# Other planned lengths, hand-over times and a scatter-first rule in the plan that orders a fused adaLN block with attention and MoE

## What was changed

Most planned lengths get other values. The time from the end of an operation to the start of one that waits for it is now given by the pair of engines. The inputs of the first sequence, the modulation, the bias table and the late weights each get a planned arrival, in place of one for the late weights. In the scheduler, a tile's first store (`back0`) isn't placed as long as a scatter that is ready would have to wait for it to land. The operations, their dependences, buffers and tiles are as before. The diff, cut; the parts left out change lengths in the same way.

```diff
@@ -99,8 +99,10 @@
 
 SPARE = 1
 CHAIN = ("f1", "c1", "b1", "f2", "c2", "b2", "h")
-HOP = {"pe": 0.25, "act": 0.08, "dve": 0.08, "pool": 0.08, "sp": 2.4}
-GAP = {"pe": 0.0, "act": -0.09, "dve": -0.08, "pool": 0.05, "sp": 0.1}
+ENGINES = ("pe", "act", "dve", "pool", "sp")
+HOP = {"pe": (0.15, 0.21, 0.21, 0.235, 0.34), "act": (0.145, 0.034, 0.033, 0.275, 0.2), "dve": (0.147, 0.034, 0.0, 0.086, 0.03),
+       "pool": (0.146, 0.034, 0.105, 0.1, 0.03), "sp": (2.2, 2.0, 2.0, 2.2, 0.1)}
+GAP = {"pe": 0.0, "act": -0.11, "dve": -0.083, "pool": 0.05, "sp": 0.1}
 
 
...
@@ -151,11 +153,11 @@
     def f1(self, i):
         if i > 2:
             self.op(("x", i, "load"), "sp", 0.4, [("b1", i - 3, "x1")])
-        last = self.op(("f1", i, "centre"), "pe", 0.54, ([("x", i, "load")] if i > 2 else []) + ([("f1", i - 1, "xn")] if i else []), ONE)
-        last = self.chain("f1", i, last, ("ss", "dve", 0.75), ("root.n1", "pool", 0.95))
+        last = self.op(("f1", i, "centre"), "pe", 0.547, ([("x", i, "load")] if i > 2 else [("w", 0, "x")]) + ([("f1", i - 1, "xn")] if i else []), ONE)
+        last = self.chain("f1", i, last, ("ss", "dve", 0.775), ("root.n1", "pool", 1.025))
         last = self.op(("f1", i, "xn"), "act", 0.62, [last] + ([("f1", i - 1, "turn")] if i else []), (), "mine")
-        last = self.op(("f1", i, "turn"), "pe", 0.28, [last] + self.before("f1", i), ONE)
-        last = self.op(("f1", i, "aff"), "act", 0.56, [last] + ([("c1", i - 2, "v")] if i > 1 else []), (), "mine")
+        last = self.op(("f1", i, "turn"), "pe", 0.274, [last] + self.before("f1", i), ONE)
+        last = self.op(("f1", i, "aff"), "act", 0.564, [last, ("w", 0, "mod")] + ([("c1", i - 2, "v")] if i > 1 else []), (), "mine")
         last = self.chain("f1", i, last, ("qk", "pe", 0.9, ONE))
...
-        self.op((job, i, "vz"), "act", 0.5 if a == 1 else 0.8, [(job, i, "v")], (), X)
+        self.op((job, i, "vz"), "act", 0.445 if a == 1 else 0.925, [(job, i, "v")], (), X)
         last = self.op((job, i, "begin"), None, 0.0, ([(job, i - 1, "qmax")] if i else []) + [(front, i, "end")])
         for t, (qt, gs) in enumerate(SCORES[a]):
-            last = self.op((job, i, "s%d" % t), "pe", 0.44 if a == 1 or len(gs) > 1 else 0.33, [last], TWO, mode=1)
-            self.op((job, i, "m%d" % t), "dve", 1.15 if len(gs) == 1 else 1.2, [last], (), (job, i, "s%d" % t))
-        last = self.op((job, i, "mx"), "dve", 0.6, [(job, i, "m%d" % t) for t in range(len(SCORES[a]))])
-        last = self.op((job, i, "mxrows"), "pe", 0.48, [last], ONE)
-        self.op((job, i, "clear"), "pool", 0.2, [last])
-        last = self.op((job, i, "qmax"), "dve", 0.7, [last], (), (job, i, "mxrows"))
+            last = self.op((job, i, "s%d" % t), "pe", 0.444 if a == 1 or len(gs) > 1 else 0.336, [last, ("w", 0, "bias")], TWO, mode=1)
+            self.op((job, i, "m%d" % t), "dve", 1.216, [last], (), (job, i, "s%d" % t))
+        last = self.op((job, i, "mx"), "dve", 0.565, [(job, i, "m%d" % t) for t in range(len(SCORES[a]))])
+        last = self.op((job, i, "mxrows"), "pe", 0.444, [last], ONE)
+        self.op((job, i, "clear"), "pool", 0.153, [last])
+        last = self.op((job, i, "qmax"), "dve", 0.685, [last], (), (job, i, "mxrows"))
         pe = self.op((job, i, "weights"), None, 0.0, [last] + self.before(job, i))
         for sid in WEIGHTS[a]:
             k = int(sid[1:])
             if sid[0] == "e":
                 pe = self.op((job, i, sid), "pe", 0.44 if a == 1 or len(PAIRS[a][k][1]) > 1 or not PAIRS[a][k][0] else 0.33, [pe], TWO, mode=1)
-                self.op((job, i, "x%d" % k), "act", 1.05, [pe] + ([(job, i, "c%d" % (k - 2))] if k > 1 else []), (), (job, i, sid))
+                self.op((job, i, "x%d" % k), "act", 1.023, [pe] + ([(job, i, "c%d" % (k - 2))] if k > 1 else []), (), (job, i, sid))
             else:
-                pe = self.op((job, i, sid), "pe", 0.45, [pe, (job, i, "x%d" % k)] + ([(job, i, "vz")] if not k else []),
+                pe = self.op((job, i, sid), "pe", 0.474, [pe, (job, i, "x%d" % k)] + ([(job, i, "vz")] if not k else []),
                              (X,) if not k else (), mode=2)
         self.op((job, i, "end"), None, 0.0, [pe])
...
     def h(self, i):
-        last = self.op(("h", i, "tok"), "pe", 0.8, [("b2", i, "end")] + self.before("h", i), ONE)
-        last = self.op(("h", i, "rows"), "act", 0.40, [last] + ([("h", i - 2, "end")] if i > 1 else []))
-        last = self.op(("h", i, "top"), "dve", 1.5, [last], (), "mine")
-        twice = self.op(("h", i, "twice"), "pool", 0.9, [last])
-        self.op(("h", i, "gap"), "act", 0.25, [last])
-        self.op(("h", i, "both"), "pool", 1.3, [last])
-        self.op(("h", i, "comb"), "dve", 0.5, [("h", i, "gap")])
-        self.op(("h", i, "resid"), "pool", 1.4, [("b2", i, "end")])
+        last = self.op(("h", i, "tok"), "pe", 0.59, [("b2", i, "end")] + self.before("h", i), ONE)
+        last = self.op(("h", i, "rows"), "act", 0.384, [last] + ([("h", i - 2, "end")] if i > 1 else []))
+        last = self.op(("h", i, "top"), "dve", 1.897, [last], (), "mine")
+        twice = self.op(("h", i, "twice"), "pool", 0.718, [last])
+        self.op(("h", i, "gap"), "act", 0.203, [last])
+        self.op(("h", i, "both"), "pool", 0.481, [last])
+        self.op(("h", i, "comb"), "dve", 0.556, [("h", i, "gap")])
+        self.op(("h", i, "resid"), "pool", 1.752, [("b2", i, "end")])
         self.op(("h", i, "kept"), "sp", 0.4, [("h", i, "resid")])
-        rank = self.op(("h", i, "rank"), "pe", 0.3, [("h", i, "both"), ("h", i, "comb")], ONE)
-        last = self.op(("h", i, "slot"), "dve", 1.0 if i + 1 not in [e for _, e in PARTS] else 3.0, [rank], (), "mine")
+        rank = self.op(("h", i, "rank"), "pe", 0.14, [("h", i, "both"), ("h", i, "comb")], ONE)
+        last = self.op(("h", i, "slot"), "dve", 0.69 if i + 1 not in [e for _, e in PARTS] else 3.0, [rank], (), "mine")
         for q in range(2 * KT):
-            last = self.op(("h", i, "scatter%d" % q), "pool", 1.2, [last, twice] + ([("h", i - 1, "scatter3")] if i and not q else []))
+            last = self.op(("h", i, "scatter%d" % q), "pool", 0.98, [last, twice] + ([("h", i - 1, "scatter3")] if i and not q else []))
         self.op(("h", i, "end"), None, 2.0, [last])
 
     def weights(self):
         last = ("f1", 0, "root.n1")
-        for n, us in enumerate((2.8, 6.0, 2.8, 6.0, 1.5)):
+        for n, us in enumerate((2.75, 6.03, 2.75, 6.03, 2.1)):
             last = self.op(("w", 0, n), "pool", us, [last, ("w", 0, "load")])
 
     def moe(self):
...
-                load = self.op(key + ("sp",), "sp", 1.0, after + ([("moe", of[done - 1], "sp")] if done else []))
-                self.op(key + ("pe",), "pe", 0.24, before + [load], ONE)
-                self.op(key + ("to",), "dve", 0.12, [load] + ([("moe", KIND["dn"][done - 4], "landed")] if done > 3 else []))
-                self.op(key + ("act",), "act", 0.6, [key + ("pe",)] + ([("moe", KIND["gu"][HC * (done - 1) - 1], "pe")]
+                load = self.op(key + ("sp",), "sp", 0.4, after + ([("moe", of[done - 1], "sp")] if done else []))
...
-                last = self.op(key + ("act",), "act", 0.42, [key + ("pe",)] + ([("moe", of[done - 2], "landed")] if done > 1 else []),
+                last = self.op(key + ("act",), "act", 0.383, [key + ("pe",)] + ([("moe", of[done - 2], "landed")] if done > 1 else []),
                                (), "mine")
-                last = self.op(key + ("back0",), "pool", 1.2, [last, ("moe", KIND["tr"][done], "to")]
+                last = self.op(key + ("back0",), "pool", 0.96, [last, ("moe", KIND["tr"][done], "to")]
                                + ([("moe", of[done - 1], "back1")] if done else []))
-                last = self.op(key + ("back1",), "pool", 1.2, [last])
+                last = self.op(key + ("back1",), "pool", 0.96, [last])
                 self.op(key + ("landed",), None, 2.0, [last])
...
 
-        eng = self.ops[a][0]
-        return 0.0 if eng is None or eng == "pe" == self.ops[n][0] else HOP[eng]
+        eng, to = self.ops[a][0], self.ops[n][0]
+        return 0.0 if eng is None or eng == "pe" == to else HOP[eng][ENGINES.index(to or "act")]
 
     def run(self):
...
@@ -334,7 +336,7 @@
 
         def step(key):
             eng, us = self.ops[key][0:2]
-            return us + HOP[eng] if eng else us
+            return us + HOP[eng][1] if eng else us
 
         open_ = dict(waits)
...
@@ -354,6 +356,7 @@
 
         while ready:
             best = None
+            waiting = min((t for k, t in ready.items() if rowwise(k) == "scatter"), default=math.inf)
             for k, t in ready.items():
                 eng, us, _, take, _, _ = self.ops[k]
                 if eng is None:
@@ -378,6 +381,8 @@
                 t = max(t, clock[eng])
                 if rowwise(k):
                     t = max(t, landed["scatter"], landed["back"] if rowwise(k) == "scatter" else 0.0)
```

(54 more changed lines are left out.)

## The program it belongs to

```python
mod = (silu(c) @ wmod).reshape(16, 6, 1, 128)       # sa, ca, ga, sb, cb, gb; |ga|, |gb| at least 0.25
h = layernorm(x) * (1 + ca) + sa
x = x + ga * attention_with_position_bias(h)        # softmax(q k / sqrt(8) + bias) v, Wo
h = layernorm(x) * (1 + cb) + sb
x = x + gb * ffn_block(h)

def ffn_block(x):
    h = x + causal_attention_with_rope(rmsnorm(x, g1))
    return h + moe(rmsnorm(h, g2))

def moe(x):                                         # 8 experts, hidden 384
    topw, topi = top_k(softmax(x @ w_router), 2)    # weights divided by their sum
    eo = [silu(x @ wg[e]) * (x @ wu[e]) @ wd[e] for e in experts]
    return sum of eo over the two chosen experts, with topw
```

## Where the time went without the edit

| | |
|---|---|
| median of 3 runs | 931.41 us (925.42 to 933.26) |
| profiled execution | 929.0 us, span 926.9 us, mean granted clock 0.972 |
| TensorE matmul busy | 804.8 us, 87% of the span |
| VectorE, ScalarE, GpSimd busy | 617.2, 535.9 and 318.1 us |
| filler matmuls | 132, 42.2 us busy |
| chain of waits, by engine | TensorE 45%, VectorE 23%, issue 12% |

### Profiler output for the unedited kernel

How to read it: one execution, slowest core, us unless ns; L and a number is a source line. 1 busy time by engine, 2 the same in 40 slices (tenths; PEclk the granted TensorE clock), 3 DMA queues, 4 the chain that set the end, 5 groups by cost and what they waited for, 6 DMA issues and landing times.

```text
span 926.9 us, 36245 instructions
## 1 busy us (share of the span) xinstructions
PE 804.8 (87%) x15170; PEld 489.6 (53%) x15170; DVE 617.2 (67%) x1534; ACT 535.9 (58%) x942; POOL 318.1 (34%) x449
## 2 busy tenths in 40 slices
PE   5879899999989989988988899988899898839895
PEld 3334445545544554554444655656465675628792
DVE  2565676886778586568766867668584784617772
ACT  3436576767866857675547565854548464315552
POOL 2342103322231432433332212245323644614441
PEclk9989899999999999999999999999999999969997
DMA  7997600000000000000001000011100111114624
GB/s 164 370 324 245 208 3 24 17 17 18 20 22 12 25 6 17 25 20 14 20 20 42 25 26 26 8 31 48 37 23 20 46 31 51 41 54 144 175 76 128
DMA packets 50574, 60.77 MB, mean 66 GB/s; under 512 B 6000, under 2 KB 36976, under 8 KB 50032
## 3 DMA queue, kind: packets, MB, share of 16 engines
q1 hardware_dynamic: 35152, 27.06, 10.3%
q10 hardware_dynamic: 10272, 21.14, 7.1%
q0 software_dynamic: 4992, 10.27, 3.3%
HBM read 22.79 MB, written 35.65 MB: 63 GB/s over the span
## 4 chain that ended last, share of the span: by engine, by line
PE 45%; DVE 23%; issue 12%; ACT 6%; DMA 5%; POOL 5%; another core or an unknown queue 2%; SPq 0%; POOLq 0%; DVEq 0%; ACTq 0%
DVE row_max L1354 14%; PE ps L957 9%; PE ps L817 7%; PE ps L784 6%; POOL eo_rows L1671 4%; PE ps L795 3%; PE ps L831 2%; PE ps L1041 2%; PE ps L840 2%; DMA slot_rows<-rows,slots 2%; PE ps L823 2%; ACT probs L1193 2%; DVE ctx_tok L1373 1%; PE ps L1033 1%
## 5 line engine op out<-in xcount | busy, mean ns | idle before, releaser
L1354 DVE TENSOR_REDUCE row_max<-ps 128x4 f32<-128x1024 f32 (+1 forms) x256 | 267.9, 1075 | 92.9 <-PE ps L795 58.6
L1193 ACT ACTIVATE probs<-ps 128x1024 f32<-128x1024 f32 x128 | 130.8, 1027 | 82.0 <-PE ps L817 74.1
L1671 POOL DMA_INDIRECT eo_rows<-eo_t,to_t x92 | 90.0, 979 | 110.2 <-ACT eo_t L1234 87.4
L784 PE MATMUL ps<-bias_t,ch 64*32 64x512 f16 x2048 | 108.8, 391 | 18.3 <-DVE row_max L1354 9.2
L1193 ACT ACTIVATE stage<-ps 128x1024 f32<-128x1024 f32 x96 | 97.3, 1029 | 30.7 <-PE ps L823 22.9
L1657 POOL DMA_INDIRECT slot_rows<-rows,slots x64 | 64.8, 1012 | 106.3 <-DMA slot_rows<-rows,slots 63.8
L1033 PE MATMUL ps<-xT_t,wgu_hi 128*128 128x256 f16 x276 | 76.4, 277 | 11.1 <-ACT xT_t L1220 4.5
L1228 ACT ACTIVATE gate_t<-ps 128x256 f32<-128x256 f32 x138 | 51.8, 384 | 57.4 <-PE ps L1035 49.8
L1506 DVE SCALAR_TENSOR_TENSOR gate_s<-gate_t,ps 128x256 f32<-128x256 f32 x138 | 57.2, 414 | 40.5 <-ACT gate_t L1228 35.9
L957 PE MATMUL ps<-probs,v_pad 128*32 128x256 f32 x1024 | 82.8, 393 | 1.4 <-ACT probs L1193 1.1
L1035 PE MATMUL ps<-xT_t,wgu_lo 128*128 128x256 f16 x276 | 76.0, 275 | 0.2 <-issue 0.2
(11 more groups left out here) (166 smaller groups left out, 1540.7 us busy)
## 6 DMA issues: line engine op xcount, KB each, us to landing
slot_rows<-eo_g ACTq DMA_DIRECT2D x1, 12642.0 KB, 51.3
slot_rows<-eo_g ACTq DMA_DIRECT2D x1, 7998.0 KB, 27.0
x_t<-slot_rows SPq DMA_DIRECT2D x46, 129.0 KB
eo_g<-eo_rows SPq DMA_DIRECT2D x16, 256.0 KB
xT<-in_x SPq DMA_DIRECT2D x16, 128.0 KB, 2.1
kept<-resid SPq DMA_DIRECT2D x16, 128.0 KB
resid_b<-kept SPq DMA_DIRECT2D x16, 128.0 KB, 2.3
out_dram<-outT SPq DMA_DIRECT2D x16, 128.0 KB
```

The source lines that it names most:

```text
L784: eng.matmul(ps[HR * c:HR * (c + 1), two[r], :].rearrange("p (j s) -> p j s", j=2), csth("flip")[half, :], bias_t[half, way, 2 * g:2 * g + ...
L1193: eng.activation(probs[a][:, 2 * (k % 2):2 * (k % 2) + 2, :], both_of("c%d" % a, i, "e%d" % k), ACT.Exp).then_inc(z["exp"], 1)
L1354: ins = eng.tensor_reduce(row_max[a][:, qt, 4 * g:4 * g + 4].rearrange("p (r j) -> p r j", r=2), of_heads, AX.X, ALU.max)
L1671: eng.indirect_dma_start(out=eo_rows, out_offset=bass.IndirectOffsetOnAxis(ap=to_t[:, done % 4, t:t + 1].bitcast(U32), axis=0), in_=eo_t[: ...
```

## Timing with the edit

Change in run time: +2.3%.

The kernel after takes 950.67 us (median of 10 runs, 946.78 to 959.26) against 931.32 us before (10 runs, 925.42 to 933.26): 1.0227 times as long, 95% interval 1.0192 to 1.0262. (The ratios in this document are estimated from all runs of a comparison, and are not the quotients of the two medians, here 1.021.) It is slower by 2.3%, where 922 us was forecast.

What follows compares the result with a forecast made beforehand. The prediction took TensorE to set the pace for most of the kernel (busy 91.35 of 100 us in 300 to 400 us). Its sum was 931.4 - 6 - 3 = 922.4 us; it forecast 922.0 us, range 909 to 938.

Steps and rivals of the forecast that it cites:

- only waits and fillers can change: Whole kernel: the diff changes no instruction's work, only the planned order, so it can move only waits and filler matmuls.
- the rule takes about 6 us off the gap before the second group's tiles: Gap at 809 to 826 us: last sequence's scatters start before the last pair of stores, 4.8 to 7.7 us off, 6 taken.
- a plan with lengths nearer to the trace wins 3 us net: Where TensorE sets the pace, some 8 us per 100 us open at most: wins a few, loses others, 3 us net off.
- attention's stretch could get emptier: Reordered streams misfit bank and buffer releases; TensorE's idle share 8.65 to 11 us per 100 us, 941 us; 0.15 slower by over 1%.

## Review

### Why the prediction was wrong, and what it had right

The main cause of the 2.3% is the new planned lengths, those of the tiles' work above all. With the new lengths alone, the kernel took 1.0168 times the time before (1.0135 to 1.0201). With the lengths of the tiles' work put back, and all else of the change kept, it took 931.0 us, 1.0013 times the kernel before (0.999 to 1.0037), against 950.7 us. They act through the order that the list scheduler makes: the instructions are the same but for 25 fillers. How the new order costs the time is known only in part: over the whole span TensorE's idle time grew by 5.9 us, and its busy time at the lower clock by 10 us, which costs up to 5; that is about half of the 23 us between the two traces.

- **That only waits and fillers can change: right.** The trace after has 25 matmuls more, all fillers (157 against 132), and the same work else.
- **That the rule takes about 6 us off the gap before the second group's tiles: right, by the rule alone.** With only the rule added the kernel took 0.9932 times the time before (0.9892 to 0.9972), 6.3 us less, and the path from the last slots to the first tile shrank from 20.6 to 15.7 us. In the whole change that path is 16.3 us, but there the rule is nearly idle: without it the last sequence's scatters have the same places in the plan. That the path got 4.3 us shorter there too was luck.
- **That a plan with lengths nearer to the trace wins 3 us net: this step failed.** The new lengths alone cost 1.7% (1.0168, 1.0135 to 1.0201), some 16 us, with the rest of the plan as before; in the whole change the last sequence's slots were ready 28.6 us later than before (833.4 against 804.8 us). The prediction took a more faithful model for a better order. It is not the same: what the greedy scheduler gives shifts with every number. Two further reasons are arguments that no run here shows: a length in the plan may also serve as slack, and the new lengths describe an instruction's busy time, not the time until the next can follow (a store to DRAM was busy 0.96 us, and stores started 1.26 us apart).
- **That this mismatch on GpSimd was the culprit, the first theory after the result: also wrong.** With stores and scatters planned at 1.2 us again the steps of attention no longer stood behind stores on GpSimd (1.5 us of such delay after 500 us, against 10.0), and the kernel still took 948.5 us, 1.0194 (1.0146 to 1.0242).
- **That attention's stretch could get emptier, the way named for a slower time, at 941 us: right in kind, wrong in place and size.** With 60% of the matmul work started, the two kernels are level (499.9 and 500.1 us), within the 8 us by which the weighting matters. The loss of 24 us lies between 500 and 872 us, where tiles run beside attention and in the gap behind. From 60% to 90% of the work, 20 us were lost: 6.8 us are more idle time of TensorE, and up to 8.6 us are the lower clock (mean granted clock 0.97 against 1.00, so 17 us at 1.2 GHz), which the prediction had not priced. About 5 us are in the busy time and not divided further. Of these sums, 4 us of idle time and 3.4 us at the lower clock belong to a wait that the kernel before has too, just ahead of its 500 us.
- **The range (909 to 938) left out how far any new order moves this kernel.** All lengths times 1.001, which means nothing, cost 1.0% (1.0103, 1.0064 to 1.0143); times 1.002, it was 0.2% (1.0021, 0.9986 to 1.0055). The kernel after with all lengths times 0.999 took 1.0145 times the time before (1.0098 to 1.0192).

How sure the cause is: plans with the old lengths gave ratios of 0.993 to 1.010 in six orders, plans with the new ones 1.0145 to 1.023 in four, so chance alone, of about 1%, is unlikely to explain the change; the orders of a set are alike in long stretches, though, and the intervals of the nearest two ratios overlap. The new arrivals made no difference (0.9982, 0.9958 to 1.0007). The new hand-overs (1.0073, 1.0049 to 1.0096) can't be told from chance. That the tiles' lengths carry the loss rests on one order, with these lengths put back. Its step of 2.1% is twice the largest that the meaningless scalings made, and its order on TensorE differs from that of the kernel after only behind the first tile. But it is no mere undoing: of the 20 us lost from 60% to 90% of the work it won back 7, and 14 in the next part, where left-over tiles kept TensorE busy 7.15 of 15 us in the gap. Nor are the tiles' lengths the whole cause in every setting: with the new lengths alone, 15 us were lost before the first tile ran. No run put only the tiles' new lengths into the kernel before. Which of the tiles' lengths does it (TensorE's, VectorE's, the tile load's) stays open.

### What to carry to other kernels

Where a greedy plan on the host sets a kernel's order, a change of its numbers is a new draw: run one or two scalings without meaning, such as all lengths times 1.001, and believe only what is larger than they do. A plan whose numbers are nearer to the trace need not give a better order; here it gave a worse one. Judge such a change by the time at which each share of the critical engine's work is done; that finds the stretch, but look whether the same wait fell on different sides of a cut, and test a single striking wait before it is blamed.

### What the runs showed of the hardware

What time at TensorE's lower clock costs depends on where it falls. In the kernel after the granted clock fell to 0.50 behind a stretch with an idle time of 1.79 us (waiting for ScalarE), and stayed there for 10.3 us in which TensorE was busy throughout:

```profile
751.00:754.50 3.50, 1.71 (x32) 1.06 (x30) 0.94 (x5) 2.43 (x5) 2.28 (x3) 1.00 0.21 57
754.50:764.80 10.30, 10.30 (x181) 5.62 (x179) 4.54 (x21) 4.49 (x6) 2.98 (x6) 0.50 0.11 31
```

In the kernel before the longest time at that level fell on the gap, where TensorE had work for 4.26 of 17.1 us:

```profile
812.50:829.60 17.10, 4.26 (x19) 2.41 (x20) 0.40 (x2) 0.98 (x2) 3.84 (x4) 0.50 0.17 46
```

So the mean clocks of the two traces, 0.972 and 0.969, are nearly the same, while 31 us of busy time were at the lower level before and 41 us after.

Indirect DMAs that GpSimd issues are busy for 0.96 us but take longer until the next can start and until they have landed. Stores issued one after the other, with nothing to wait for, started 1.26 us apart. The chain of waits of the kernel after has them to their landing:

```profile
806.36 2.35 DMA slot_rows<-rows,slots
808.71 0.27 issue
808.98 4.10 DMA slot_rows<-rows,slots
```

One scatter landed 2.35 us after its start, the next 4.10 us. The Trainium skill says of such DMAs ("Perfetto Trace Analysis", section "DMA Instruction — SWDGE (GPSIMD)") that the profiled end is when the descriptors have been generated, not when the data have been moved. This trace agrees: 0.96 us of busy time, 2.35 and 4.10 us to the landing.
